# Attention inner loop: the value products of one pair of heads are issued in two parts instead of one

## The chip, the cores and the metric

The kernel runs on one core of one Trainium2 chip, in one launch. The metric is the device time of that launch in microseconds (us); for the kernel before three runs are at hand, and one further execution was recorded by the profiler.

## What is computed

Four sequences of 512 tokens of width 128 go through a residual block: causal attention with 16 heads of width 8 and rotary embedding, a mixture-of-experts layer, a gated convolution and scan, and the mixture-of-experts layer again, each behind a layer norm. Only the attention is touched here:

```
q, k, v = (x @ W.T).reshape(b, n, 16, 8).transpose(0, 2, 1, 3)    # for Wq, Wk, Wv
q, k = _rope(q), _rope(k)
scores = einsum('bhqd,bhkd->bhqk', q, k) / 8 + add_mask            # causal
attn = softmax(scores, axis=-1)
out = einsum('bhqk,bhkd->bhqd', attn, v)
```

## The kernel before

Everything is written by hand, engine by engine, with semaphores between the engines; each engine does its instructions in the order in which the code issues them. Below, TensorE is PE, VectorE DVE, ScalarE ACT, as in the profile.

**The loop.** The attention runs over 32 pairs of heads (`PAIRS`, counted by n: four sequences of eight pairs). For one pair the work is this:

- The scores with queries on the partitions are made by PE in three units, here S0, S1 and S2 (`scores`, L1311 and the mask L1316): S0 holds query tiles 0 and 1, S1 tile 2, S2 tile 3. DVE takes the row maxima of each (`row_max`, L1875), splits them into parts (L1884), PE turns them (`turn_max`, L1325), ACT copies them (L978) and a DMA writes them beside the queries.
- The scores are made a second time with keys on the partitions and the maxima already subtracted, again in three units, here T0, T1 and T2 (`scores_T`, L1340 and the mask L1345): T0 holds key tile 0 (512 queries), T1 key tile 1 (384), T2 key tiles 2 and 3 (256 and 128). ACT takes the exponential of each unit into `probs` (`exps`, L955).
- The value products, here V (`weigh_values`, L1365): `probs` of each key tile times the values, for both heads, into one PSUM bank (`PV_BANK`). The output is only 32 columns of the array wide. Key tiles 0 and 3 of a head go to one group of 32 columns and tiles 1 and 2 to another (`HALVES`), so that with two heads the four groups work beside each other, each over 512 + 128 or 384 + 256 queries.
- After every second pair ACT copies that bank to `weighed` (`take_weighed`, L960), PE turns it (`weighed_T`, L1375, here w), and DVE divides by the sums (`divide`, L1892 and L1893).

**The order on PE.** Step n of the loop at the end of the PE program issues: S0 and S1 of pair n+2, `turn_max(n + 1)`, V of pair n-1, T0 of pair n, S2 of pair n+2, T1 and T2 of pair n, and on even n the unit w; in some steps a layer norm's transposes or the projections of a later sequence follow. A step is named below by the time at which its V starts.

**The buffers.** All units but V and the turned maxima share a ring of three PSUM slots (`RING`, `ring_order`). A unit waits in `give` until the unit three places ahead of it in the ring has been read. So S2 waits for DVE's maxima of S0, T1 for the maxima of S1, T2 for the exponential of T0, the next unit (w, or the next S0) for the maxima of S2. V waits for the exponential of T2 of its pair (`read_by(("T", n, 2))`), and on even pairs for the copy L960 of the two pairs before.

**The order on ACT.** In step n: the copy L978, the exponential of T0, on even n the copy L960, which waits until V of pair n-1 has been done (`pv_made`), then the exponentials of T1 and T2, then extra work. **On DVE**: the maxima of S0, S1, S2 of pair n+2, the split, on even n the division, which waits for w, then extra work (reductions L1915 and products L1928 on the experts' weights).

The two lines that matter most are

```
act.wait_ge(pv_made, 2 * g + 2)                                # take_weighed
pe.wait_ge(slot_free[slot_of(unit)], filled(unit) - 1)         # give
```

Of the kernel before, what the change touches and what calls it, by code (L numbers as in the profile page):

```python
# [18 lines left out]
TT = L // P  # L19
# [237 lines left out]
def hybrid_block_kernel(nc, x_in, wqkv_in, wo_in, bo_in, w1_in, b1_in, w2_in, b2_in, wg_in, gate_rows_in,  # L257
# [3 lines left out]
    with ExitStack() as ctx:  # L261
# [3 lines left out]
        def sem(name):  # L265
            return ctx.enter_context(nc.semaphore(name))
# [208 lines left out]
        pv_cleared = sem("pv_cleared")  # L475
        pv_made = sem("pv_made")
        weighed_ready = sem("weighed_ready")
# [100 lines left out]
        def slot_of(unit):  # L578
            return TURN[unit] % RING
# [4 lines left out]
        def filled(unit):  # L584

            return TURN[unit] // RING + 1
# [683 lines left out]
        def _(pe):  # L1270
            def give(unit):
                if filled(unit) > 1:
                    pe.wait_ge(slot_free[slot_of(unit)], filled(unit) - 1)
                return bank(unit)

            def read_by(unit):
                pe.wait_ge(slot_free[slot_of(unit)], filled(unit))

            def pre_tokens(a):
                to = give(("xn", a))  # L1280
                for t in range(TT):
                    pe.wait_ge(xna_ready, a * TT + t + 1)
                    mm = pe.transpose(ps[:, to, t * P:(t + 1) * P], xn[:, t, :], ident[:])
                mm.then_inc(slot_full[slot_of(("xn", a))], 1)
# [16 lines left out]
            def scores(n, u):  # L1301
                a, p = divmod(n, HP)
                to = give(("S", n, u))
                if u == 0 and p == 0:
                    pe.wait_ge(placed, 16 * len(PLACINGS) * (a + 1))
                o = 0
                for t in MAX_UNITS[u]:
                    keys = P * (t + 1)
                    for h in range(2):
                        rows = slice(W2 * h, W2 * h + MAX_AT)  # L1310
                        pe.matmul(ps[:, to + h, o:o + keys], q1T[rows, a % 2, p, t * P:(t + 1) * P],  # L1311
                                  kT[rows, a % 2, p, 0:keys], start=True, stop=False)
                    for r in range(2):
                        for h in range(2):
                            rows = slice(W2 * h, W2 * h + W2)
                            mm = pe.matmul(ps[:, to + h, o + keys - P:o + keys], neg_eye[rows, r, :], mask_qk[rows, r, :],  # L1316
                                           start=False, stop=(r == 1))
                    o += keys
                mm.then_inc(slot_full[slot_of(("S", n, u))], 1)

            def turn_max(n):
                pe.wait_ge(split_done, n + 1)
                if n >= 2:
                    pe.wait_ge(max_copied, n - 1)
                pe.transpose(half_bank(n)[0:4 * TT, 0:P], max_words[:, n % 2].bitcast(BF16).rearrange("p h k -> p (h k)"),  # L1325
                             ident16[:]).then_inc(max_turned, 1)

            def scores_T(n, u):
                a, p = divmod(n, HP)
                to = give(("T", n, u))  # L1330
                if n == 0 and u == 0:
                    zero_products(ps[:, to, :], 8)
                if u == 0:
                    pe.wait_ge(max_placed[n % 2], 32 * (n // 2 + 1))
                o = 0
                for j in PROB_UNITS[u]:
                    size = L - P * j
                    for h in range(2):
                        rows = slice(W2 * h, W2 * h + MAX_AT + 2)
                        pe.matmul(ps[:, to + h, o:o + size], kT[rows, a % 2, p, j * P:(j + 1) * P],  # L1340
                                  q1T[rows, a % 2, p, j * P:L], start=True, stop=False)
                    for r in range(2):
                        for h in range(2):
                            rows = slice(W2 * h, W2 * h + W2)
                            mm = pe.matmul(ps[:, to + h, o:o + P], neg_eye[rows, r, :], mask_kq[rows, r, :],  # L1345
                                           start=False, stop=(r == 1))
                    o += size
                mm.then_inc(slot_full[slot_of(("T", n, u))], 1)

            def weigh_values(n):  # L1350
                a, p = divmod(n, HP)
                if p == 0:
                    read_by(("v", a))
                if n == 0:
                    pe.wait_ge(pv_cleared, 1)
                if n >= 2 and n % 2 == 0:
                    pe.wait_ge(weighed_ready, n // 2)
                read_by(("T", n, 2))
                at = {j: PROB_AT[u] + sum(L - P * i for i in PROB_UNITS[u] if i < j) for u in range(3) for j in PROB_UNITS[u]}
                for j in range(TT):  # L1360
                    half = 0 if j in HALVES[0] else 1
                    for h in range(2):
                        group = OW * (2 * half + h)
                        at_v = (((a % 2) * TT + j) * HP + p // 2 * 2 + h) * VS + VW * (p % 2)
                        mm = pe.matmul(ps[group:group + OW, PV_BANK, j * P:L],  # L1365
                                       v_flat[:, at_v:at_v + OW],
                                       probs[:, n % 2, h, at[j]:at[j] + L - P * j],
                                       start=(p % 2 == 0 and j == HALVES[half][0]), stop=(j == HALVES[half][1]), skip_group_check=True)
                mm.then_inc(pv_made, 1)

            def weighed_T(g):
                to = give(("w", g))
                pe.wait_ge(weighed_ready, g + 1)
                for t in range(TT):
                    mm = pe.matmul(ps[:, to, t * Q * VW:(t + 1) * Q * VW], weighed[:, t * P:(t + 1) * P], fold[:], start=True, stop=True)  # L1375
                mm.then_inc(slot_full[slot_of(("w", g))], 1)

            def post_tokens(a):
                to = give(("at", a))
                read_by(("w", 4 * a + 3))  # L1380
                for t in range(TT):
                    mm = pe.transpose(ps[:, to, t * P:(t + 1) * P], att[:, t, :], ident[:])
                mm.then_inc(slot_full[slot_of(("at", a))], 1)

            def project(a):
                to = give(("wo", a))
                read_by(("at", a))
                for t in range(TT):
                    mm = pe.matmul(ps[:, to, t * D:(t + 1) * D], attT[:, t * P:(t + 1) * P], wo[:], start=True, stop=True)
                mm.then_inc(slot_full[slot_of(("wo", a))], 1)  # L1390

            def zero_products(to, products):

                zeros = weighed[:].bitcast(BF16)
                for _ in range(products):
                    pe.matmul(to, zeros[:, 0:P], zeros[:, 0:L], start=True, stop=True, skip_group_check=True)
# [35 lines left out]
            for n in range(PAIRS):  # L1432
                a, p = divmod(n, HP)
                ahead = n + 2 < PAIRS
                if ahead:
                    scores(n + 2, 0)
                    scores(n + 2, 1)
                if n + 1 < PAIRS:
                    turn_max(n + 1)
                if n >= 1:  # L1440
                    weigh_values(n - 1)
                scores_T(n, 0)
                if ahead:
                    scores(n + 2, 2)
                scores_T(n, 1)
                scores_T(n, 2)
                if n >= 2 and n % 2 == 0:
                    weighed_T(n // 2 - 1)
                if a >= 1 and p == 1:
                    post_tokens(a - 1)  # L1450
                if a >= 1 and p == 2:
                    project(a - 1)
                if n in XN_IN:
                    pre_tokens(XN_IN[n])
                if n in Q_IN:
                    pre_rows(Q_IN[n], "q")
                if n in K_IN:
                    pre_rows(K_IN[n], "k")
                if n in V_IN:
                    pre_values(V_IN[n])  # L1460
            weigh_values(PAIRS - 1)
            pe.wait_ge(scan_in, 16 * len(scan_loads))
            pe.wait_ge(ffn_in, 16 * len(ffn_loads))
# [936 lines left out]
```

## Time and profile before

| | us |
|---|---|
| median of three runs | 604.45 |
| lowest and highest of them | 600.65, 604.67 |
| the profiled execution | 601.57 |
| its span, first to last instruction | 599.8 |
| PE, DVE, ACT busy in the span | 499.1, 434.5, 331.9 |

The profiled execution has 1.77 us outside its span. A row of the timeline gives the start, the duration, the engine, the line, the operation with its operands, the number of merged instructions, and in brackets the idle time of the engine just before it with what ended it. A V of four tiles and two heads shows 16 matmuls, as each f32 product goes through the array twice.

### The profile page before, as it was taken

What the parts mean: (1) busy time and instruction counts of PE and PEld (TensorE: products, weight loads), DVE (VectorE), ACT (ScalarE), POOL (GpSimd) and SP (SyncE); (2) the same over time, 40 slices, a digit from 0 to 9 for tenths busy, and PEclk for the clock granted to TensorE, in tenths of its full rate; (3) what the DMA queues carried; (4) which work ended last, traced back from release to release, by engine and by line L of the source; (5) the groups of instructions that cost most, each with busy time, mean ns of one, the idle gap of its engine ahead of it and who ended that gap; (6) DMA issues with size and microseconds to landing.
All of it is one profiled execution on the core that took longest, in us unless ns stands there. A gap on an engine that the chain in (4) does not pass through costs nothing.

```text
span 599.8 us, 14220 instructions
## 1 busy us (share of the span) xinstructions
PE 499.1 (83%) x4981; PEld 324.0 (54%) x4981; DVE 434.5 (72%) x1162; ACT 331.9 (55%) x509; POOL 263.8 (44%) x247
## 2 busy tenths in 40 slices
PE   7878879987988868779998997779989968999940
PEld 2435446554655537435687875224545545878730
DVE  4659795687788867787277875599889753777845
ACT  1337556563677762357277774145757833767830
POOL 5409550018000017687245555383256770455550
PEclk9999998997999995789899999888999987999995
DMA  3763532432431372111478671899000014786616
GB/s 120 202 275 97 155 109 59 120 110 57 115 92 29 109 215 63 33 40 51 141 219 252 189 214 37 223 202 152 11 28 27 32 50 138 218 264 201 178 44 208
DMA packets 85708, 76.14 MB, mean 127 GB/s; under 512 B 9645, under 2 KB 72614, under 8 KB 85382
## 3 DMA queue, kind: packets, MB, share of 16 engines
q1 hardware_dynamic: 76320, 57.86, 36.5%
q0 software_dynamic: 4544, 9.38, 4.5%
q10 hardware_dynamic: 4774, 7.98, 3.7%
q8 instruction: 42, 0.69, 0.5%
q14 instruction: 28, 0.23, 0.1%
HBM read 37.88 MB, written 30.88 MB: 115 GB/s over the span
## 4 chain that ended last, share of the span: by engine, by line
PE 41%; DVE 29%; ACT 9%; issue 6%; DMA 5%; another core or an unknown queue 5%; POOL 2%; SPq 2%; ACTq 0%; DVEq 0%; POOLq 0%
DVE max_words L1875 7%; PE ps L1613 5%; PE ps L1627 4%; PE ps L1628 3%; PE ps L1365 3%; PE ps L1375 3%; ACT probs L955 2%; PE ps L1483 2%; PE ps L1340 2%; PE ps L1291 2%; DVE probs L2136 2%; DMA arena<-y_dram 2%; ACT arena L1155 2%; DVE stats L1834 2%
## 5 line engine op out<-in xcount | busy, mean ns | idle before, releaser
L884 POOL DMA_INDIRECT y_dram<-arena,goes_to x78 | 84.3, 1080 | 89.4 <-DVE goes_to L2124 63.4
L1875 DVE TENSOR_REDUCE max_words<-ps 128x2 f32<-128x256 f32 (+3 forms) x128 | 98.2, 818 | 24.7 <-PE ps L1316 24.5
L955 ACT ACTIVATE probs<-ps 128x768 f32<-128x768 f32 (+1 forms) x96 | 81.1, 885 | 49.3 <-PE ps L1345 49.2
L730 POOL TENSOR_TENSOR rstd<-var_eps,minus_half 128x4 f32<-128x4 f32 x16 | 17.5, 1094 | 145.1 <-DVE var_eps L1842 145.1
L1155 ACT ACTIVATE arena<-ps,up_back 128x512 f32<-128x512 f32 x78 | 53.1, 681 | 48.0 <-PE ps L1613 26.6
L875 POOL DMA_INDIRECT rows_dram<-probs,idx x64 | 68.1, 1063 | 23.4 <-issue 18.9
L1627 PE MATMUL ps<-w,probs 128*128 x312 | 60.7, 273 | 10.2 <-DVE probs L2136 9.3
L1613 PE MATMUL ps<-arena 128*128 128x128 f16 x936 | 64.9, 219 | 4.4 <-DVE arena L2130 4.0
L2136 DVE SCALAR_TENSOR_TENSOR probs<-arena,hid_scale,probs 128x512 f16<-128x512 f32 x78 | 58.5, 750 | 11.7 <-ACT probs L1160 7.0
L1613 PEld LDWEIGHTS ps<-arena 128*128 128x128 f16 x936 | 57.7, 97 | 16.8 <-issue 9.4
L1160 ACT ACTIVATE probs<-arena,hid_scale 128x512 f16<-128x512 f32 x78 | 56.3, 722 | 2.6
L1628 PE MATMUL ps<-w,probs 128*128 x312 | 56.1, 219 | 0.3 <-issue 0.3
L2144 DVE TENSOR_REDUCE arena<-ps 128x128 f32<-128x256 f32 x78 | 32.9, 422 | 27.6 <-PE ps L1628 19.1
L1340 PE MATMUL ps<-heads_arena 64*128 64x512 bf16 (+3 forms) x256 | 37.7, 308 | 14.4 <-ACT probs L955 8.0
L1483 PE MATMUL ps<-w,ident_f 128*128 128x512 f16 x144 | 41.9, 417 | 5.0 <-ACT heads_arena L1131 1.7
L1311 PE MATMUL ps<-heads_arena 62*128 62x128 bf16 (+3 forms) x256 | 37.0, 308 | 9.6 <-DVE max_words L1875 8.1
L1365 PE MATMUL ps<-probs,v_tok 128*32 128x256 f32 (+3 forms) x512 | 42.7, 450 | 2.6 <-ACT probs L955 2.6
L1627 PEld LDWEIGHTS ps<-w,probs 128*128 128x128 f16 x312 | 30.5, 98 | 16.6 <-issue 12.6
L1316 PE MATMUL ps<-mask_qk,neg_eye 64*128 64x128 bf16 x512 | 34.8, 220 | 0.0
L1345 PE MATMUL ps<-mask_kq,neg_eye 64*128 64x128 bf16 x512 | 32.1, 220 | 0.0
L1628 PEld LDWEIGHTS ps<-w,probs 128*128 128x128 f16 x312 | 30.5, 98 | 1.3 <-issue 1.3
L1111 ACT ACTIVATE arena<-ps,b,up_back 128x512 f32<-128x512 f32 x32 | 23.2, 772 | 12.8 <-DVE arena L2109 7.6
(242 smaller groups left out, 1040.9 us busy)
## 6 DMA issues: line engine op xcount, KB each, us to landing
arena<-weights_dram SPq DMA_DIRECT2D x78, 256.0 KB
rows_dram<-grids SPq DMA_DIRECT2D x64, 260.0 KB, 4.1
heads_arena<-q_words SPq DMA_DIRECT2D x45, 128.0 KB, 2.4
qk_sb<-rows_dram SPq DMA_DIRECT2D x78, 65.0 KB
arena<-in_w ACTq DMA_DIRECT2D x2, 2304.0 KB
weights_dram<-w SPq DMA_DIRECT2D x2, 1152.0 KB, 8.0
arena<-y_dram SPq DMA_DIRECT2D x16, 128.0 KB, 5.1
arena<-y_dram ACTq DMA_DIRECT2D x16, 128.0 KB, 5.4
```

The costliest lines, as they stand in the source:

```text
L875: nc.gpsimd.indirect_dma_start(rows_dram[r].ap(), bass.IndirectOffsetOnAxis(ap=idx[:, r, b, t, k:k + 1], axis=0), xrow_words_of(r, b)[:, t ...
L884: nc.gpsimd.indirect_dma_start(y_dram.ap(), bass.IndirectOffsetOnAxis(ap=goes_to[:, n % AT_GO:n % AT_GO + 1], axis=0), y_t[:, n % YT, :], ...
L955: nc.scalar.activation(probs[:, n % 2, :, PROB_AT[u]:PROB_AT[u] + size], ps[:, of:of + 2, 0:size], ACT.Exp).then_inc(slot_free[slot_of(("T ...
L1155: nc.scalar.activation(hid_t[:, n % HT, :], ps[:, of, :], ACT.Gelu, scale=up_back[:]).then_inc(bank_free[of], 1)
L1160: nc.scalar.activation(hid16_t[:, n % HT, 0, :], hid_t[:, n % HT, :], ACT.Identity, scale=hid_scale[:]).then_inc(high_t_ready, 1)
L1365: mm = pe.matmul(ps[group:group + OW, PV_BANK, j * P:L], v_flat[:, at_v:at_v + OW], probs[:, n % 2, h, at[j]:at[j] + L - P * j], start=(p ...
L1483: pe.matmul(ps[:, to, :], ident_f16[:], w1[:, 0, 0, :], start=True, stop=True, skip_group_check=True)
L1613: mm = pe.matmul(ps[:, to, c * P:(c + 1) * P], w1t[:, s % WT, w, c * P:(c + 1) * P], xgT[:, n % GT, v, :], start=False, stop=(v == 1), ski ...
L1627: pe.matmul(halves, hid16_t[:, n % HT, 0, c * P:(c + 1) * P], parts, start=(c == 0), stop=False, skip_group_check=True)
L1628: mm = pe.matmul(halves[:, 0, :], hid16_t[:, n % HT, 1, c * P:(c + 1) * P], parts[:, 0, :], start=False, stop=(c == C - 1), skip_group_che ...
L1875: ins = nc.vector.tensor_reduce(max_words[:, n % 2, :, t], ps[:, of:of + 2, o:o + keys], AX.X, ALU.max)
L2136: nc.vector.scalar_tensor_tensor(hid16_t[:, n % HT, 1, :], hid_t[:, n % HT, :], hid_scale[:], hid16_t[:, n % HT, 0, :], ALU.mult, ALU.subt ...
```

## The change

`weigh_values` takes a range of key tiles. Key tiles 0 and 1 (here Va) stay where V stood, ahead of T0, with all waits of V; key tiles 2 and 3 (here Vb) are issued between T1 and T2 of the same step, and the signal `pv_made` now comes behind Vb. The last V, behind the loop, stays whole.

```
-            def weigh_values(n):
+            def weigh_values(n, tiles=range(TT)):
...
-                for j in range(TT):
+                for j in tiles:
...
-                mm.then_inc(pv_made, 1)
+                if tiles[-1] == TT - 1:
+                    mm.then_inc(pv_made, 1)
...
                 if n >= 1:
-                    weigh_values(n - 1)
+                    weigh_values(n - 1, range(0, 2))
                 scores_T(n, 0)
                 if ahead:
                     scores(n + 2, 2)
                 scores_T(n, 1)
+                if n >= 1:
+                    weigh_values(n - 1, range(2, TT))
                 scores_T(n, 2)
```

On PE, in the step n = 1, the kernel before has this order from `turn_max` (L1325) over V (L1365), T0 (L1340, 512 wide), S2 (L1311) and T1 (384 wide) to the start of T2 (256 wide):

```order
L1325 MATMUL ps<-ident,max_words 16x128
L1365 MATMUL ps<-probs,v_tok 32x512 x2
L1365 MATMUL ps<-probs,v_tok 32x384 x2
L1365 MATMUL ps<-probs,v_tok 32x256 x2
L1365 MATMUL ps<-probs,v_tok 32x128 x2
L1340 MATMUL ps<-heads_arena 128x512 x2
L1345 MATMUL ps<-mask_kq,neg_eye 128x128 x4
L1311 MATMUL ps<-heads_arena 128x512 x2
L1316 MATMUL ps<-mask_qk,neg_eye 128x128 x4
L1340 MATMUL ps<-heads_arena 128x384 x2
L1345 MATMUL ps<-mask_kq,neg_eye 128x128 x4
L1340 MATMUL ps<-heads_arena 128x256 x2
```

At the same place of the changed kernel stands (its line L1366 is L1365 of before):

```order
L1325 MATMUL ps<-ident,max_words 16x128
L1366 MATMUL ps<-probs,v_tok 32x512 x2
L1366 MATMUL ps<-probs,v_tok 32x384 x2
L1340 MATMUL ps<-heads_arena 128x512 x2
L1345 MATMUL ps<-mask_kq,neg_eye 128x128 x4
L1311 MATMUL ps<-heads_arena 128x512 x2
L1316 MATMUL ps<-mask_qk,neg_eye 128x128 x4
L1340 MATMUL ps<-heads_arena 128x384 x2
L1345 MATMUL ps<-mask_kq,neg_eye 128x128 x4
L1366 MATMUL ps<-probs,v_tok 32x256 x2
L1366 MATMUL ps<-probs,v_tok 32x128 x2
L1340 MATMUL ps<-heads_arena 128x256 x2
```

The products of widths 256 and 128 have moved behind T0, S2 and T1; nothing else has moved. The same holds for each of the steps n = 1 to 31 (in the last two there is no S2).

On ACT the order of an even step is the same in both kernels, with the copy L960 between the exponential of T0 (512 wide) and that of T1:

```order
L978 COPY max_rows<-ps 16x128 [waits max_placed1,max_turned]
L955 ACTIVATE probs<-ps 128x2x512 [waits pv_made,slot_full1]
L960 COPY weighed<-ps 128x512 [waits pv_made]
L955 ACTIVATE probs<-ps 128x2x384 [waits slot_full0]
L955 ACTIVATE probs<-ps 128x2x384 [waits slot_full1]
```

Here nothing has moved, but the signal `pv_made` for which L960 waits is now given behind T1 of the same step instead of ahead of T0.

## Rows read from the trace of the kernel before

**Rows 1.** Windows: PE, PEld, DVE, ACT, POOL busy (instructions), granted clock, DMA share, GB/s.
```profile
43.70:226.00 182.30, 153.16 (x2170) 97.66 (x2169) 144.39 (x274) 113.40 (x178) 49.26 (x32) 0.96 0.38 106
88.00:95.50 7.50, 7.14 (x65) 4.90 (x65) 4.63 (x9) 1.81 (x3) 0.00 (x0) 0.54 0.14 38
```
**Rows 2.** Waits, 42 to 226 us: waiting engine and line, releaser: total, times, longest.
```profile
DVE rec L1892 <- PE ps L1375: 17.3, 13, 4.5
...
PE ps L1340 <- ACT probs L955: 8.0, 16, 0.5
...
PE ps L1340 <- DVE max_words L1875: 4.7, 13, 0.4
```
**Rows 3.** Timeline: a V at half clock with its T0, and the last V.
```profile
93.08 2.34 PE L1365 MATMUL ps<-probs,v_tok 128*32 128x512 f32 x16
95.35 0.39 PE L1340 MATMUL ps<-heads_arena 64*128 64x512 bf16 x2
...
222.76 1.28 PE L1365 MATMUL ps<-probs,v_tok 128*32 128x512 f32 x16 [1.86 <-ACT probs L955]
...
224.12 0.59 ACT L960 COPY weighed<-ps 128x512 f32<-128x512 f32 x1 [1.42 <-PE ps L1365]
```
**Rows 4.** Timeline: the odd step whose V starts at 177.32.
```profile
177.32 1.29 PE L1365 MATMUL ps<-probs,v_tok 128*32 128x512 f32 x16
...
178.59 3.01 DVE L1875 TENSOR_REDUCE max_words<-ps 128x2 f32<-128x256 f32 x4
...
180.53 0.34 PE L1340 MATMUL ps<-heads_arena 64*128 64x384 bf16 x2 [0.36 <-DVE max_words L1875]
...
180.82 0.27 PE L1340 MATMUL ps<-heads_arena 64*128 64x256 bf16 x2
...
181.02 1.51 ACT L955 ACTIVATE probs<-ps 128x768 f32<-128x768 f32 x2 [0.91 <-PE ps L1345]
...
181.66 0.23 PE L1311 MATMUL ps<-heads_arena 62*128 62x128 bf16 x2 [0.29 <-DVE max_words L1875]
```
**Rows 5.** Timeline: the even step behind it, to the start of the next V.
```profile
182.55 1.88 DVE L1875 TENSOR_REDUCE max_words<-ps 128x2 f32<-128x256 f32 x3
...
182.59 1.28 PE L1365 MATMUL ps<-probs,v_tok 128*32 128x512 f32 x16
...
183.80 0.39 PE L1340 MATMUL ps<-heads_arena 64*128 64x512 bf16 x2
...
184.34 1.02 ACT L955 ACTIVATE probs<-ps 128x1024 f32<-128x1024 f32 x1 [1.02 <-PE ps L1345]
...
184.49 0.34 PE L1340 MATMUL ps<-heads_arena 64*128 64x384 bf16 x2
...
185.26 0.58 ACT L960 COPY weighed<-ps 128x512 f32<-128x512 f32 x1
...
185.42 0.28 PE L1340 MATMUL ps<-heads_arena 64*128 64x256 bf16 x2 [0.49 <-ACT probs L955]
...
185.99 1.08 PE L1375 MATMUL ps<-fold,weighed 128*128 128x64 f32 x8
...
187.79 1.29 PE L1365 MATMUL ps<-probs,v_tok 128*32 128x512 f32 x16
```
**Rows 6.** Timeline: an odd step (V at 119.92) without a wait of T1.
```profile
119.74 1.89 DVE L1875 TENSOR_REDUCE max_words<-ps 128x2 f32<-128x256 f32 x3 [1.03 <-PE ps L1316]
...
121.68 2.50 ACT L955 ACTIVATE probs<-ps 128x1024 f32<-128x1024 f32 x3 [1.26 <-PE ps L1345]
...
122.76 0.28 PE L1340 MATMUL ps<-heads_arena 64*128 64x256 bf16 x2 [0.51 <-ACT probs L955]
...
124.23 1.29 PE L1365 MATMUL ps<-probs,v_tok 128*32 128x512 f32 x16
```
**Rows 7.** Timeline: T1 and w of the even step whose V starts at 124.23.
```profile
127.02 0.34 PE L1340 MATMUL ps<-heads_arena 64*128 64x384 bf16 x2 [0.36 <-DVE max_words L1875]
...
128.15 1.10 PE L1375 MATMUL ps<-fold,weighed 128*128 128x64 f32 x8 [0.29 <-DVE max_words L1875]
```

More of the change, by code:

```diff
@@ L1348, in scores_T @@
                 mm.then_inc(slot_full[slot_of(("T", n, u))], 1)
-            def weigh_values(n):
+            def weigh_values(n, tiles=range(TT)):
                 a, p = divmod(n, HP)
[L1352 to L1358, printed above, removed]
+                if tiles[0] == 0:
+                    if p == 0:
+                        read_by(("v", a))
+                    if n == 0:
+                        pe.wait_ge(pv_cleared, 1)
+                    if n >= 2 and n % 2 == 0:
+                        pe.wait_ge(weighed_ready, n // 2)
+                    read_by(("T", n, 2))
                 at = {j: PROB_AT[u] + sum(L - P * i for i in PROB_UNITS[u] if i < j) for u in range(3) for j in PROB_UNITS[u]}
-                for j in range(TT):
+                for j in tiles:
                     half = 0 if j in HALVES[0] else 1
```

## The prediction

> **What bounds the kernel now.** I read the windows first. The loop that the change touches runs from 43.7 to 226 us, 182.3 of the 599.8 us, with PE busy for 153.16, DVE for 144.39 and ACT for 113.40 of them [rows 1]. No engine is full, so the pace is set by who waits for whom, and the waits come next. Before its T units PE stood idle 16 times for an exponential, 8.0 us in all and 0.5 each, and 13 times for row maxima, 4.7 us in all and 0.36 each [rows 2]. DVE in turn stood 17.3 us waiting for w before its division [rows 2]. The timeline shows which unit each wait is. In the step at 182.59 the one that waits for the exponential is T2: the exponential of T0 runs from 184.34 to 185.36 and T2 starts at 185.42 [rows 5]. In the step at 177.32 the one that waits for the maxima is T1, and T2 follows it at once, 0.29 behind [rows 4]. The change puts Vb between exactly these two units. So Vb falls into an idle stretch in the one kind of step, and behind a wait that has just ended in the other.
>
> **What one V costs, whole and in parts.** A whole V takes 1.21 us from its start to that of T0 (182.59 to 183.80) [rows 5]. At the half clock level it takes 2.27 (93.08 to 95.35) [rows 3], in a stretch whose mean granted clock is 0.54 [rows 1], so nearly all of it at 1.2 instead of 2.4 GHz. The doubled part is therefore 1.06, the streaming of the columns, and 0.15 is a fixed part, the change of tile shape at both ends. The streaming follows the fullest column group, 512 + 128 queries. Va has 512 of these 640: 0.85 + 0.15 = 1.00. Vb is set by its 256: 0.42 + 0.15 = 0.57. These two are estimates by proportion. T0 thus starts 0.21 earlier behind its V, and Vb adds 0.57, a net 0.36 of PE work in a step: 0.15 for the second visit and 0.21 because tile 0 and tile 2 no longer stream beside each other. For Vb the bounds from the rows are 0.42 (no fixed part) and 1.21 (a whole V); I take 0.57, since both clock levels fit it.
>
> The Trainium skill, "TensorEngine Tiling (Array Packing)", Key Properties, says that changing the tiling mode, not just the tile, drains the engine. It speaks against a second visit to the 32-column tiles. The fixed 0.15 agrees with it. If nothing else in a step had slack, the rule would ask for 31 x 0.15 = 4.7 us; the sum below has it only where Vb is not covered.
>
> **Odd steps whose T1 waits for maxima** (V at 157.73, 167.58, 177.32, 187.78, 198.92 and 209.16; the third stands for them). The four maxima of a step run without a gap from 178.59 [rows 4], so an earlier T0 doesn't make T1 earlier: it stays at 180.53. Vb starts 0.29 later, at 180.82, and T2 at 181.39 instead of 180.82. The exponential of T2 ends 1.42 after T2 starts (122.76 to 124.18) [rows 6], so at 182.81 instead of 182.53 [rows 4], and the next V, which reads it, starts at 182.86 instead of 182.59: +0.27. On PE itself S0 slides from 181.66 [rows 4] to about 181.95, which is not later than that.
>
> **The even step behind them** (162.38, 172.12, 182.59 and 192.77). V is late by 0.27, T0 by 0.06 (183.86), its exponential ends at 185.42. T1 comes 0.69 behind T0 as before, at 184.55, the maxima having ended at 184.43 [rows 5]; Vb at 184.84; T2 at 185.48, set by the exponential. Now the added wait: the copy L960 needs Vb done. The copy can start 1.36 after the start of a whole V (222.76 to 224.12) [rows 3], 0.15 more than V's 1.21, so 0.72 after Vb: 185.56. Before, it ran at 185.26, right at the end of the exponential, and w followed 0.15 after the copy's end (185.84 to 185.99) [rows 5]. At worst w therefore starts at 186.29, +0.30. The lower bound is w behind T2 at the distance of 0.57 that it has now: 186.05, +0.06. Queued behind the copy on ACT are the exponentials of T1 and T2, and behind w on PE the next S0; DVE waits for w. I take +0.15 for the two steps together, between the ends and nearer the lower one since the last products of Vb are the narrow ones. Four such pairs: +0.6.
>
> **Pair 198.92 and 203.57.** Here the even step is DVE-set too. In such a step, as at 124.23, T1 starts at 127.02 and w at 128.15, held until then by the maxima [rows 7]. With Vb at 127.31 the copy starts at 128.03, ends at 128.61 and w starts at up to 128.76, +0.61; with T2 at 127.88 and 0.57 to w the lower bound is 128.45, +0.30. I take +0.45. Steps of this kind that stand alone are 84.29, 124.23 and 134.28 (the first and the last at half clock): 3 x 0.45 = +1.35; the pair +0.45.
>
> **Odd steps without a wait of T1** (68.33, 119.92, 129.97). The maxima of S1 end at 121.63 [rows 6], so T1 can start at 121.69. T0 and its exponential are 0.21 earlier, Vb starts at 121.98 and ends at 122.55, when the exponential (121.68 - 0.21 + 1.02 = 122.49) [rows 5, 6] has just ended. T2 gains 0.21, and so does V, which follows T2's exponential closely [rows 6]: 3 x -0.2 = -0.6. In the last two steps of the loop (no S2, no maxima) the same holds: -0.4, against +0.27 for the odd step 209.16 ahead of them, -0.1 together.
>
> **The rest.** Even steps with neither (49.62, 61.35, 99.77, 112.94, 151.58): T2 gains, but w waits for the copy, as above with a V that is not late; between -0.1 and +0.1, taken as 0. In 43.77 and 106.38 a further unit behind T2 slides with it: +0.45 for both. In 55.27 +0.1. In 73.55, 79.36, 93.07 and 145.47 a longer wait for DVE or for the exponential covers it: 0; if it didn't, 0.3 each.
>
> **The sum.** +0.6 + 0.45 + 1.35 - 0.6 - 0.1 + 0.45 + 0.1 = +2.25 us, all of it in the loop; what follows starts that much later. The profiled execution took 601.57, so it becomes 603.8. That execution lies near the lower of the two levels of the runs, whose median is 604.45 and which reach from 600.65 to 604.67; the middle of all four executions is 603.0. Adding 2.25 gives 605.3. With Vb at its lower bound the sum is about +0.2, with Vb at a whole V it passes +15.
>
> **Rivals.**
> 1. *Vb is wholly covered.* The 16 waits for an exponential are 0.5 each [rows 2], as long as Vb's columns; if in all of them T0's 0.21 comes through and elsewhere nothing is lost, the time falls by 16 x 0.21 = 3.4: 599.6 from 603.0. For it: the clean odd steps show just that. Against it: on even steps the copy stands behind Vb, and 13 T1s wait for maxima that don't move.
> 2. *PE's added work counts in every step* (the slower side). PE is busy 84% of the loop [rows 1]; if the maxima come to end ahead of T1 nowhere and w always waits for Vb, each of the 31 steps pays the net 0.36: +11.2, 614.2. Its place is the gap between T1 and T2; it decides as soon as Vb's fixed part is over some 0.3, since then the 0.5 of the wait no longer holds it in the exponential-set steps. Against it: those 16 waits. A milder form, in which it counts in 22 of them, gives +7.9, 610.9.
> 3. *A different fall of the clock.* Ahead of the half-clock stretch at 88 PE waited for DVE [rows 1]; the change moves work behind such a wait, to Vb. One more such stretch of 7 us would cost some 3.5 us, one fewer gives as much: 609 or 602.
>
> **How the numbers follow.** About 1% (6.0 us) is what a measurement of this kernel can tell from no change. The forecast gets 0.58, rival 1 0.18, rival 2 with its milder form 0.16, rival 3 0.08. The forecast and rival 1 lie within 1% but for a little of rival 1 (0.03 faster). Of rival 2 most, 0.12, and of rival 3 0.03 lie above. Faster 0.03, same 0.82, slower 0.15. The range takes rival 1 in at 600.5 and ends at 611, inside rival 2, with less than 2 in 10 outside.
>
> **What would show it.** In the changed profile T0 should start 1.00 behind Va, T2 should be 0.86 behind T1 where T1 waits for maxima, and the waits of T units for an exponential should nearly vanish (8.0 to under 3 us). L960 should wait for the value products on most even steps, which it does not now, and DVE's wait for w should grow from 17.3. The loop should end 1 to 4 us later. The forecast is wrong if Vb takes 0.8 or more, if w is earlier than now on even steps, or if the loop's end moves by less than 0.5 us or by more than 6.

## The result, and the profile after

The changed kernel takes 611.1 us (median of 23 runs, 607.77 to 615.37) against 605.61 us of the kernel before (23 runs, 600.65 to 611.96). The ratio is 1.0091, with a 95% interval of 1.0069 to 1.0114: about 5.5 us slower, between 4.2 and 6.9. The profiled execution took 609.65 us with a span of 607.8. The one shown of before (601.57) turned out to lie near the lower end of what that kernel does: two more profiled executions of it, in a session whose 17 runs of before have a median of 610.61, took 614.20 and 611.97 us. So the two profiles are compared here step by step, not by their totals.

The timeline of the changed kernel, the odd step that answers to [rows 4] (n = 23, its V starts at 178.78; L1366 and L1879 are L1365 and L1875 of before):

```profile
182.00 0.34 PE L1340 MATMUL ps<-heads_arena 64*128 64x384 bf16 x2 [0.36 <-DVE max_words L1879]
...
182.37 0.62 PE L1366 MATMUL ps<-probs,v_tok 128*32 128x256 f32 x8
...
182.93 0.28 PE L1340 MATMUL ps<-heads_arena 64*128 64x256 bf16 x2
...
183.33 0.22 PE L1311 MATMUL ps<-heads_arena 62*128 62x128 bf16 x2
...
183.53 0.81 ACT L955 ACTIVATE probs<-ps 128x768 f32<-128x768 f32 x1 [0.24 <-PE ps L1345]
...
184.40 1.05 PE L1366 MATMUL ps<-probs,v_tok 128*32 128x512 f32 x8
```

T1 waits 0.36 for the maxima, as before. Vb starts 0.37 behind it and T2 0.56 behind Vb, so T2 comes 0.93 after T1 where it came 0.29 after it. The step takes 5.62 (178.78 to 184.40) instead of 5.27.

The even step behind it, against [rows 5]:

```profile
185.38 0.39 PE L1340 MATMUL ps<-heads_arena 64*128 64x512 bf16 x2
...
185.93 1.02 ACT L955 ACTIVATE probs<-ps 128x1024 f32<-128x1024 f32 x1 [0.78 <-PE ps L1345]
...
186.05 0.33 PE L1340 MATMUL ps<-heads_arena 64*128 64x384 bf16 x2
...
186.42 0.63 PE L1366 MATMUL ps<-probs,v_tok 128*32 128x256 f32 x8
...
187.01 0.28 PE L1340 MATMUL ps<-heads_arena 64*128 64x256 bf16 x2
...
187.13 0.58 ACT L960 COPY weighed<-ps 128x512 f32<-128x512 f32 x1 [0.18 <-PE ps L1366]
...
187.86 1.08 PE L1377 MATMUL ps<-fold,weighed 128*128 128x64 f32 x8 [0.29 <-ACT weighed L960]
```

T0 is 0.98 behind its V instead of 1.21, and its exponential ends at 186.95. But the copy L960 now waits for Vb (0.18) and starts 0.71 after Vb's start, and w waits for the copy (0.29). w stands 3.46 behind V where it stood 3.40: the gain at T0 is gone before it reaches DVE.

The waits of the changed kernel from 42 to 229 us (total, times, longest), against [rows 2]:

```profile
DVE rec L1896 <- PE ps L1377: 22.4, 14, 4.6
...
ACT weighed L960 <- PE ps L1366: 14.5, 15, 5.6
...
PE ps L1340 <- DVE max_words L1879: 5.1, 14, 0.4
...
PE ps L1377 <- ACT weighed L960: 4.4, 14, 0.4
```

The 16 waits of a T unit's matmul for an exponential, 8.0 us before, are no longer in the list: Vb stands there. In their place ACT's copy waits 15 times for the value products, where before it waited once (1.4 us, behind the last V), and PE waits 14 times for that copy, where it waited once. DVE's wait for w has grown from 17.3 to 22.4.

**Step durations.** The start of one V to the start of the next, from the timelines, repeats to 0.02 us from one execution to the next of before and of the changed kernel in 25 of the 31 steps, n = 15 among them; n = 1 differs once, by 0.11. Five steps (n = 8, 9, 16, 17 and 31) vary by up to 1.7 us, with stretches at half clock that are there in one execution and not, or elsewhere, in another. They are left out of the sums below, and so is n = 15: it takes 4.31 in before and 4.17 in the changed kernel, but 5.4 to 5.9 in the profiles of split_even, vb_tile3 and copy_later, where its split of the maxima (L1884) is long. Summed over the other 25 steps, and the measured ratio beside it as us (ratio less 1, times the median of before on the same chip):

| kernel | odd steps | even steps | 25 steps | against before | by the runs |
|---|---|---|---|---|---|
| before, three profiles | 61.5 | 76.1 | 137.6, 137.7, 137.6 | | |
| changed, two profiles | 64.0 | 78.2 | 142.2, 142.2 | +4.6 | +5.5 (4.2 to 6.9) |
| split_odd | 64.2 | 75.7 | 139.9 | +2.3 | +4.2 (2.2 to 6.0) |
| split_even | 61.3 | 79.5 | 140.8 | +3.2 | +7.8 (4.4 to 11.2) |
| copy_later | 63.9 | 81.9 | 145.8 | +8.2 | +13.3 (10.3 to 16.3) |
| vb_before_t1 | 62.2 | 73.7 | 136.0 | -1.7 | +0.2 (-2.1 to 2.4) |
| vb_t1_even | 61.5 | 74.2 | 135.7 | -1.9 | -1.3 (-3.1 to 0.5) |
| vb_best | 61.2 | 74.1 | 135.2 | -2.4 | -1.4 (-3.7 to 0.9) |
| vb_tile3 | 62.8 | 77.1 | 139.8 | +2.2 | one run, no ratio |

### The profile page after: what moved, and what is told of

It is laid out like the page before. It is cut to its first block, busy times and chain, and to the rows that moved or that the text cites. A ratio compares the mean times of both kernels' runs of the same rounds, so it can differ in the third digit from the quotient of the medians.

```text
span 607.8 us, 14220 instructions
## 1 busy us (share of the span) xinstructions
PE 508.5 (84%) x4981; PEld 312.7 (51%) x4981; DVE 438.5 (72%) x1162; ACT 334.5 (55%) x509; POOL 262.2 (43%) x247
## 4 chain that ended last, share of the span: by engine, by line
PE 27%; DVE 9%; another core or an unknown queue 6%; ACT 5%; issue 4%; DMA 2%; POOL 1%; SPq 1%; ACTq 0%; DVEq 0%; POOLq 0%
PE ps L1617 7%; PE ps L1631 4%; PE ps L1632 3%; PE ps L1487 2%; ACT arena L1155 2%; DMA arena<-y_dram 2%; PE ps L1611 2%; PE ps L1565 1%; DVE probs L2140 1%; PE ps L1605 1%; DVE x_all L2169 1%; PE ps L1703 1%; DVE x_all L2165 1%; PE ps L1693 1%
## 5 line engine op out<-in xcount | busy, mean ns | idle before, releaser
L1879 DVE TENSOR_REDUCE max_words<-ps 128x2 f32<-128x256 f32 (+3 forms) x128 | 98.0, 818 | 20.5 <-PE ps L1316 20.4
L875 POOL DMA_INDIRECT rows_dram<-probs,idx x64 | 66.1, 1033 | 26.3 <-issue 18.7
L1366 PE MATMUL ps<-probs,v_tok 128*32 128x256 f32 (+3 forms) x512 | 55.0, 453 | 2.7 <-ACT probs L955 2.3
L1311 PE MATMUL ps<-heads_arena 62*128 62x128 bf16 (+3 forms) x256 | 36.5, 305 | 10.0 <-DVE max_words L1879 8.2
L1340 PE MATMUL ps<-heads_arena 64*128 64x512 bf16 (+3 forms) x256 | 38.1, 308 | 7.3 <-DVE max_words L1879 5.1
L1340 PEld LDWEIGHTS ps<-heads_arena 64*128 64x128 bf16 x256 | 12.4, 94 | 51.3 <-issue 29.7
```

The source lines that it names most:

```text
L875: nc.gpsimd.indirect_dma_start(rows_dram[r].ap(), bass.IndirectOffsetOnAxis(ap=idx[:, r, b, t, k:k + 1], axis=0), xrow_words_of(r, b)[:, t ...
L1366: mm = pe.matmul(ps[group:group + OW, PV_BANK, j * P:L], v_flat[:, at_v:at_v + OW], probs[:, n % 2, h, at[j]:at[j] + L - P * j], start=(p ...
L1879: ins = nc.vector.tensor_reduce(max_words[:, n % 2, :, t], ps[:, of:of + 2, o:o + keys], AX.X, ALU.max)
```

## The experiments

**Two more looks at before and one at the changed kernel** (unchanged code), for what repeats.

> The kernel before once more, for its profile. If the loop outside steps 8, 9, 16 and 17 is set by the units' order alone, it takes 146.2 us again to 0.2, and only those four steps and what follows the loop differ. Rival (the first profiled execution was a lucky one in the loop too): 147 us or more.

> The kernel before a third time: how much steps 8, 9, 16, 17 and the part behind the loop vary from one execution to the next. If the 1.8 us by which the profiled pair differs more than the loop does is chance, these vary by 2 us or more.

> The changed kernel once more, for its profile. Theory: the loop outside steps 8, 9, 16 and 17 takes 150.4 us again to 0.2; the four steps differ with the clock stretches. Rival: the 4.2 us between the two kernels there are chance and shrink below 3.

Measured: over the 27 steps of the expectations (all but n = 8, 9, 16 and 17) 147.69 and 146.16 for before and 150.37 for the changed kernel. The 147.69 has 1.40 of its excess in n = 31 (5.64 instead of 4.24), whose V runs at half clock there, and 0.11 in n = 1. So the 4.6 us of the table repeat, and the totals do not. The windows show the clock's part of it, first before_look, then before_look2, then the changed kernel:

```profile
88.00:95.50 7.50, 7.21 (x69) 4.81 (x67) 4.10 (x8) 1.79 (x4) 0.00 (x0) 0.56 0.08 22
```

```profile
88.00:95.50 7.50, 6.59 (x99) 4.71 (x100) 6.31 (x12) 4.31 (x7) 0.00 (x0) 1.00 0.24 66
```

```profile
88.00:95.50 7.50, 6.72 (x99) 3.66 (x99) 5.65 (x11) 4.09 (x6) 0.00 (x0) 1.00 0.20 55
```

The fall to half clock at 88 us [rows 1] is in two of three executions of before and not in the third, with the same code. It costs there 2.6 to 3.0 us (n = 8 and 9 together take 15.48 and 15.81 with it, 12.86 without). Part of that comes back later: n = 16 and 17, which have a half-clock stretch in all three, take 17.30 and 17.59 in these two executions and 18.31 in the one without the fall at 88 us. The part behind the loop varies more: from the last copy L960 to the end of the span 375.6, 386.8 and 386.0 us in the three of before, 380.8 and 385.1 in the two of the changed kernel.

**split_odd and split_even.** The split alone on one kind of step.

```
+                split = n % 2 == 1          # split_even: == 0
                 if n >= 1:
-                    weigh_values(n - 1, range(0, 2))
+                    weigh_values(n - 1, range(0, 2) if split else range(TT))
...
-                if n >= 1:
+                if n >= 1 and split:
                     weigh_values(n - 1, range(2, TT))
```

> V is split on odd steps only (16 of 31); even steps keep the whole V ahead of T0, so the copy L960 never waits for Vb. Theory 1 (both kinds of step lose: on odd steps Vb stands behind a T1 that waits for maxima, on even steps the copy and w wait for Vb): eight odd steps at +0.35, three clean ones at -0.15, so +2 to +3.5 us against the kernel before. Rival (the copy's wait alone carries the loss): within +-1 us of before. Rival (the loss lies behind the loop, in clock stretches): +-1 in the loop, whatever the total does.

> V is split on even steps only (15 of 31). Theory 1: here V is not late, T1 waits for the maxima at 1.90 behind V, Vb ends the copy's wait 1.10 later, w comes at about 3.65 instead of 3.38 behind V: +0.2 to +0.3 in some 14 steps, +2.5 to +4 us against before. Rival (only the gap behind a T1 on odd steps costs): within +-1 us. L960's waits for the value products should be about 14 in theory 1.

Measured: 1.0069 (1.0037 to 1.0100) and 1.0129 (1.0073 to 1.0185). Both kinds of step lose, +2.3 and +3.2 in the 25 steps, and neither rival holds. The odd steps whose T1 waits for the maxima (called DVE-set here) take 0.3 to 0.36 more in the one (4.89 for 4.54 at n = 21), and most even steps 0.2 to 0.3 more in the other (5.51 for 5.20 at n = 20). The two sum to 5.5 and not to 4.6: where the odd step is late, as in the changed kernel, the even step's T1 has its maxima already, so Vb starts 2.02 behind V and not 2.28. In the timeline of split_even, n = 22, V starting at 174.74:

```profile
176.65 0.34 PE L1340 MATMUL ps<-heads_arena 64*128 64x384 bf16 x2
...
177.02 0.62 PE L1366 MATMUL ps<-probs,v_tok 128*32 128x256 f32 x8
...
177.73 0.59 ACT L960 COPY weighed<-ps 128x512 f32<-128x512 f32 x1 [0.44 <-PE ps L1366]
...
178.46 1.08 PE L1377 MATMUL ps<-fold,weighed 128*128 128x64 f32 x8 [0.32 <-ACT weighed L960]
```

The copy waits 0.44 us for Vb and w starts 3.72 behind V instead of 3.40. By the runs split_even lies 1.2 us or more above what its 25 steps show. Its one profile shows where at least a part of that lies, in n = 15, which takes 5.90 instead of 4.31:

```profile
132.57 2.38 DVE L1889 TENSOR_TENSOR max_words<-max_words 128x8 bf16<-128x8 f32 x1
132.58 2.34 POOL L768 TENSOR_TENSOR rope_c<-q_words,k_words 128x1024 f32<-128x1024 f32 x1
```

The split of the maxima on DVE (L1889, L1884 of before), 0.17 us in most steps, lasts 2.38 here, until the product L768 on POOL is done. V stands behind `turn_max` on PE, which needs the split. With these 1.6 us the traced loss is 4.8, inside the interval of the runs. That POOL's product makes the split long is not tested, and how often the two meet in the runs is not known.

**copy_later.** Is it the copy, with w behind it, or the exponentials queued behind the waiting copy?

```
                 exps(n, 0)
-                if n >= 2 and n % 2 == 0:
-                    take_weighed(n // 2 - 1)
                 exps(n, 1)
+                if n >= 2 and n % 2 == 0:
+                    take_weighed(n // 2 - 1)
                 exps(n, 2)
```

> The changed kernel with L960 moved behind the exponential of T1 on ACT, so that this exponential no longer queues behind a copy that waits for Vb. Theory 1 (on even steps it is w, behind the copy, that sets the pace): the copy ends at about 3.70 instead of 3.44 behind V, so some 0.25 more on 14 steps, 2 to 4 us slower than the changed kernel, 8 to 10 slower than before. Rival (what costs is the exponentials queued behind the waiting copy): 1 to 4 us faster than the changed kernel.

Measured: 1.0221 (1.0171 to 1.0271), 1.3% above the changed kernel by the two ratios. With T1's exponential ahead of it the copy comes later, and w with it: in the even step whose V starts at 166.06

```profile
168.08 0.62 PE L1366 MATMUL ps<-probs,v_tok 128*32 128x256 f32 x8
...
168.66 0.28 PE L1340 MATMUL ps<-heads_arena 64*128 64x256 bf16 x2
...
169.19 0.59 ACT L960 COPY weighed<-ps 128x512 f32<-128x512 f32 x1
...
169.93 1.08 PE L1377 MATMUL ps<-fold,weighed 128*128 128x64 f32 x8 [0.71 <-ACT weighed L960]
```

w starts 3.87 behind V, and most even steps grow by 0.3 to 0.4 (5.67 at n = 20 for 5.25); n = 6, 14 and 28, whose T1 comes later, behind the maxima, grow by 0.1. The chain of an even step runs over the copy and w, as theory 1 had it; the rival, faster by 1 to 4 us, falls. By the runs the loss (13.3, interval from 10.3) is over the 8 to 10 us expected and again larger than the 25 steps show; n = 15, with a split of 2.08 us, adds 1.1 in its profile.

**vb_tile3.** Only key tile 3 stands in Vb.

```
-                    weigh_values(n - 1, range(0, 2))
+                    weigh_values(n - 1, range(0, 3))
...
-                    weigh_values(n - 1, range(2, TT))
+                    weigh_values(n - 1, range(3, TT))
```

> As the changed kernel, but Vb is key tile 3 alone (128 queries) and tiles 0 to 2 stay in Va, whose fullest column group then has the 640 queries of a whole V. It measures the fixed part of a second visit by itself. If the visit has a fixed part at both ends (0.52 of the 0.94 us from T1 to T2 in the changed kernel is not columns and not T1's own), T2 starts 0.73 behind a T1 that waits for maxima, T0 stays at 1.21, and the DVE-set odd steps lose 0.1 to 0.2. If the cost goes with the columns alone (my forecast's view of the first end), T2 comes 0.5 behind T1 and those steps lose nothing.

Measured, in the even step n = 14, whose T1 waits for maxima:

```profile
127.11 0.34 PE L1340 MATMUL ps<-heads_arena 64*128 64x384 bf16 x2 [0.36 <-DVE max_words L1879]
...
127.49 0.41 PE L1366 MATMUL ps<-probs,v_tok 128*32 128x128 f32 x4
...
127.83 0.28 PE L1340 MATMUL ps<-heads_arena 64*128 64x256 bf16 x2
...
127.95 0.58 ACT L960 COPY weighed<-ps 128x512 f32<-128x512 f32 x1 [0.84 <-PE ps L1366]
```

T2 comes 0.72 behind T1, and the odd steps at n = 19 to 29 lose 0.08 to 0.14. Half the columns of Vb save 0.21 of the 0.93. So of the 0.93 of the changed kernel 0.42 are Vb's columns, 0.29 T1 itself [rows 4], and 0.22 do not depend on the columns: 0.08 between T1 and Vb, 0.14 between Vb and T2. The rows show one thing more. The copy starts 0.46 behind Vb's start when Vb holds the narrow tile 3 alone, and 0.71 when tile 2 is in it too, although tile 3 is still the last product issued and carries the signal. The signal comes after the wider products. (The profile's ends of matmuls are modelled, so the copy's start is the evidence for that.)

**vb_before_t1 and vb_t1_even.** The same split, with Vb one place earlier, on all steps and on even steps alone.

```
                 if ahead:
                     scores(n + 2, 2)
+                if n >= 1:                  # vb_t1_even: n >= 1 and n % 2 == 0, V whole on odd n
+                    weigh_values(n - 1, range(2, TT))
                 scores_T(n, 1)
-                if n >= 1:
-                    weigh_values(n - 1, range(2, TT))
                 scores_T(n, 2)
```

> Vb stands between S2 and T1 instead of between T1 and T2, on all steps. Theory 1 (place, not work, is what costs): Vb now falls into the wait of T1 for the maxima (0.36 in 13 steps), T2 still waits for the exponential, now 0.21 earlier, and Vb is done before that exponential ends, so L960 doesn't wait: 1 to 5 us faster than before, 5 to 10 faster than the changed kernel. Rival (the 0.44 us of added PE work per step count wherever they stand): 2 us or more slower than before.

> V is split on even steps only, with Vb between S2 and T1; odd steps keep the whole V ahead of T0. Theory 1 (place decides): even steps gain 0.2 as they do with Vb ahead of T1 on all steps, odd steps lose nothing, since their T1 no longer stands behind Vb: the loop outside steps 8, 9, 16 and 17 takes 143 us (146.2 before, 144.4 with all steps split there), 2 to 4 us faster than before in all. Rival (a second visit to the narrow tiles costs its PE work wherever it stands): the even steps give nothing back, within +-1 us of before or slower.

Measured: 1.0003 (0.9966 to 1.0039) and 0.9979 (0.9950 to 1.0009). The even step of vb_before_t1 whose V starts at 157.66 shows the mechanism:

```profile
158.64 0.39 PE L1340 MATMUL ps<-heads_arena 64*128 64x512 bf16 x2
...
159.18 1.02 ACT L955 ACTIVATE probs<-ps 128x1024 f32<-128x1024 f32 x1 [0.79 <-PE ps L1345]
...
159.40 0.63 PE L1366 MATMUL ps<-probs,v_tok 128*32 128x256 f32 x8
...
159.96 0.34 PE L1340 MATMUL ps<-heads_arena 64*128 64x384 bf16 x2
...
160.11 0.59 ACT L960 COPY weighed<-ps 128x512 f32<-128x512 f32 x1
...
160.84 1.07 PE L1377 MATMUL ps<-fold,weighed 128*128 128x64 f32 x8
```

Vb is done before the exponential of T0 ends (160.20), so the copy starts right at its end as in [rows 5] and w stands 3.18 behind V, 0.22 less than before. The same PE work as in the changed kernel thus gives back 0.2 us in an even step instead of taking 0.05 to 0.3. On DVE-set odd steps it costs 0.13 (4.67 for 4.54), since Vb outlasts the wait for the maxima. In the 25 steps the expectation's signs hold on both kernels: -1.7 lies in the 1 to 5 us written for vb_before_t1, and -1.9 just under the 2 to 4 written for vb_t1_even. By the runs both are the same as before within their intervals, so that either is faster than before in time is not shown.

**vb_best.** Each step with the cheapest place seen: Vb ahead of T1 on even steps and n = 3 and 31, behind T1 on n = 13 and 15, a whole V elsewhere.

> Step by step the cheapest place seen so far: Vb between S2 and T1 on even steps and on n = 3 and 31, between T1 and T2 on n = 13 and 15 (as in the changed kernel), and the whole V ahead of T0 on the other odd steps. Theory 1 (place decides, step by step): the steps outside 8, 9, 16 and 17 keep the durations each had in its own run, so they sum to 143.6 us against 146.2 of before, and the time is 2 to 4 us under before. Rival (a step's gain comes only with its neighbours split the same way): 145 us or more there, and no difference in time.

Measured: 143.65 over the 27 steps, as the sum of single gains had it, -2.4 in the 25; by the runs 0.9976 (0.9938 to 1.0015). It beats the changed kernel; over the kernel before the gain is shown in the loop's steps only, and in the time it is not resolved.

## Why the prediction was wrong in size

The direction was as written, and the losses stand in the two places that the forecast named: behind a T1 that waits for maxima, and at the copy and w. The step that failed is the even step, priced near its lower bound or at nothing, with the change of tile shape ahead of Vb left out besides. The forecast of +2.25 fell 3.2 us short of the measured 5.5, and the changed median lies 0.1 us above the range. In the 25 steps of the table, the terms of the sum come to +1.7 and the traces to +4.6:

| term of the sum | forecast | measured |
|---|---|---|
| four pairs of a DVE-set odd and an even step | +0.6 | +1.7 |
| pair 198.92 and 203.57 | +0.45 | +0.66 |
| even step 124.23, DVE-set | +0.45 | +0.58 |
| even steps "with neither" (five, taken as 0) | 0 | +0.86 |
| odd steps without a wait (68.33, 119.92) | -0.4 | -0.14 |
| 43.77 and 106.38; 55.27 | +0.55 | +0.48 |
| 73.55 and 79.39 (79.36 in the forecast), "covered" | 0 | +0.35 |
| 209.16 and the step behind it | +0.07 | +0.12 |

- **What one V costs.** Va 1.00 and Vb to T2 0.57 were right (0.98 to 1.00 and 0.56). What failed is the start of Vb: I put it 0.29 behind T1, T1's own distance to T2, since the fixed 0.15 was read as "the change of tile shape at both ends". It came from V's start to T0's start and so held the change behind V only. Vb starts 0.37 behind T1, and T2 comes 0.93 behind it, not 0.86. The fixed part of a visit is 0.22 (vb_tile3), and every step with Vb on its path pays the missing 0.08. The Trainium skill's rule on the drain ("TensorEngine Tiling (Array Packing)", Key Properties) agrees with a cost at each change, ahead of Vb as well as behind it.
- **Odd steps whose T1 waits.** Right in place, +0.30 to +0.36 for the forecast +0.27; the 0.08 is the difference.
- **The even steps: the step that failed most.** The worst case was nearly right and the value taken was not. For the even step behind a late odd one the worst case had w 3.43 behind its V (182.86 to 186.29), and it stands 3.46 behind. I took +0.15 for the pair, between +0.06 and +0.30 and nearer the lower bound, "since the last products of Vb are the narrow ones"; the pairs cost 0.40 to 0.48. The signal comes after the wide products: the copy starts 0.71 behind Vb, where the forecast's worst case had 0.72. The Trainium skill, "TensorE: Matmul & The Clock Gate", Part 3, The mechanism, states that matmuls end in the order in which they are issued, so that a signal on the last stands for all of them; vb_tile3 (0.46) against the changed kernel (0.71) agrees with it. The same waiting copy made the five even steps, taken as 0, cost 0.17 each. There T1 starts 1.77 behind V, when the maxima end, and the forecast's own distances from it (0.29 to Vb, 0.72 to the copy, 0.73 to w) give 3.51 for w instead of 3.41: the +0.1 that it named as the upper bound. The missing 0.08 makes the rest (3.58).
- **Odd steps without a wait.** T2 and V were to come 0.21 earlier; the two at 119.92 and 129.97 gained 0.14 each, since Vb's later start holds T2 at 2.71 behind V. The one at 68.33 gained nothing: its next V waits for a split of the maxima on DVE.
- **"Covered" steps.** 73.55 and 79.39 lost 0.22 and 0.13, within the 0.3 named for a cover that fails.
- **Rivals.** Rival 1 (wholly covered) holds for T2's wait, which vanished, and falls at w, as the argument against it said. Rival 2 (the added PE work counts everywhere) falls: vb_before_t1 has the same added work, its 25 steps are 1.7 us shorter than before, and by the runs it lies at most 2.4 us above, the end of its interval. Rival 3 (a different fall of the clock) is real, but before has both cases: the fall at 88 us is there in two of its three profiles. PE's wait for the maxima that the rival names is not in rows 1; the trace has it (1.51 us, to 87.52), and it stands just as long in before_look2, where no fall follows. Neither profile of the changed kernel shows that fall; whether the change makes it rarer is not shown.
- **The level.** The 603.0 to which the sum was added rested on four executions of a kernel whose 23 runs have a median of 605.61. These 2.6 us and the 3.2 of the change make up the miss of 5.8: on a level of 603.0 the measured 5.5 would have given 608.5, inside the range.

Left open: by the runs the changed kernel loses 5.5 (4.2 to 6.9) and its 25 steps show 4.6; the rest is inside the interval and was not traced to a place.

## What to carry to other kernels

When work is moved into a gap, follow the signal that it gives, not only the gap: here the idle PE time was filled, but the copy that waits for the moved products sits on the chain over w to VectorE. One place earlier the same products fill a wait and their signal still comes in time. Where a row bounds a cost from both sides and a consumer stands behind it, take the end that the waiting instruction's own rows give (start of the whole to start of its reader), and count a change of tile shape ahead of the moved work as well as behind it.

## What was not expected of the hardware

- A second visit to the 32-column tiles between two units of 64-row tiles costs 0.22 us beside its columns, 0.08 ahead and 0.14 behind.
- Most steps of this loop repeat to 0.02 us over the executions, while the clock's fall to the half level at 88 us comes in one execution of the same code and not in the next, and makes the two steps there 2.6 to 3.0 us longer. Within one kernel the runs span more than 10 us, over twice what the loop's change amounts to.
- A small product on DVE, the split of the maxima of 128x8, takes 0.17 us in most steps and up to 2.4 us where it lies over a product of POOL (L768 in split_even, 2.38 beside 2.34). Every split over 0.3 us in the twelve profiles lies over one, but some of 0.17 do too.
